# Transposes moved ahead of the scores, PSUM banks dealt out anew, transposed probabilities in two buffers

## The edit

PE's order within a slot becomes: transposes of u-1, scores of u, attention of u-2, all four query and key projections of u+1, values of u+1, output projection of u-2. The transposes go into the banks of the attention (first half) and of the query and key projections (second half); the values and the output projection go into the four banks of the scores. The transposed probabilities have one buffer for each layer. The waits follow the banks: the scores now wait for the output of u-3 to be taken out of PSUM, the first transposes for the low part of the attention output of u-3, and the transposes stand ahead of the scores of the next unit with their wait for the division. On ACT the two copies of transposed probabilities come first in the slot, and normalising a finished block is split in two, its second half behind the second key copy. On DVE the low parts of the attention output are interleaved with the sums, and taking out the output comes ahead of the statistics of layer 1 and of the new key mask. In the last slots the output projection of unit 126 comes ahead of the transposes of unit 127. The arithmetic stays as it was. Blank lines and the ends of the ACT and DVE lists are left out of the diff.

```diff
...
         soft = [sb(f"soft{l}", [P, HALVES, ROW_TILES, HALF_PAIRS, KT, CHUNK]) for l in range(LAYERS)]
-        softT = sb("softT", [P, HALVES, 2, HALF_PAIRS, ROW_TILES, CHUNK])
+        softT = [sb(f"softT{l}", [P, HALVES, 2, HALF_PAIRS, ROW_TILES, CHUNK]) for l in range(LAYERS)]
         top = sb("top", [P, LAYERS, HALVES, SOFTMAXES])
         total = sb("total", [P, LAYERS, HALVES, SOFTMAXES])
         inv_total = sb("inv_total", [P, LAYERS, HALVES, SOFTMAXES])
...
         scores = pb("scores", [P, ROW_TILES, BLK])
-        probsT = scores[:, :, :].rearrange("p (f c) (j r q) -> p f c j r q", f=HALVES, r=ROW_TILES, q=CHUNK)
-        proj = [pb("proj0", [P, BLK]), pb("proj1", [P, BLK])]
-        att = [pb("att0", [P, BLK]), pb("att1_ps", [P, BLK])]
+        att = pb("att", [P, KT, BLK])
+        proj = pb("proj", [P, 2, BLK])
+        probsT = [t[:, :, :].rearrange("p c (j r q) -> p c j r q", r=ROW_TILES, q=CHUNK) for t in (att, proj)]
         stage = res[:, :, :, :].rearrange("p a k t -> p (a k t)")
...
             def project(l, what, m, bank, filled):
                 cols = slice((what * KT + m) * P, (what * KT + m + 1) * P)
-                passes(proj[bank][:, :],
+                passes(proj[:, bank, :],
                        [(w[:, k, cols], c[:, k, :]) for w, c in
                         ((w_in_lo[l], ctx_hi), (w_in_hi[l], ctx_lo), (w_in_hi[l], ctx_hi)) for k in range(KT)],
                        filled)
...
             def project_values(l, half):
                 for j in range(2):
                     tok = slice((2 * half + j) * P, (2 * half + j + 1) * P)
-                    passes(att[half][:, j * CH:(j + 1) * CH],
+                    passes(scores[:, half, j * CH:(j + 1) * CH],
                            [(c[:, k, tok], w[:, k, 2 * CH:3 * CH]) for w, c in
                             ((w_in_lo[l], ctx_hi), (w_in_hi[l], ctx_lo), (w_in_hi[l], ctx_hi)) for k in range(KT)],
                            v_filled if j == 1 else None)
...
                 if m == 0:
-                    if exists(u - 4, UNITS):
-                        pe.wait_ge(w_taken, 2 * u - 7 + bank)
+                    reached(pe, softT_stored, 2 * u - 2)
                 else:
                     pe.wait_ge((k_stored, q_stored)[bank], 2 * u + 1)
...
             def fill_v(u, l, half):
-                if exists(u - 3, UNITS):
-                    pe.wait_ge(o_lo_stored, 2 * u - 5 + half)
+                reached(pe, masked, 2 * u)
                 project_values(l, half)
             def fill_out(u, l, m):
-                if exists(u + 3, UNITS):
-                    pe.wait_ge((k_stored, q_stored)[m], 2 * u + 8)
+                if exists(u + 2, UNITS):
+                    pe.wait_ge(masked, 2 * u + 6)
                 else:
                     pe.wait_ge(w_taken, 2 * u - 1 + m)
                 pe.wait_ge(o_lo_stored, 2 * u + 2)
-                passes(proj[m][:, :],
+                passes(scores[:, 2 + m, :],
                        [(w[:, k, m * P:(m + 1) * P], o[:, k, :]) for w, o in
                         ((w_out_lo[l], o_hi), (w_out_hi[l], o_lo), (w_out_hi[l], o_hi)) for k in range(KT)],
                        w_filled)
...
                 pe.wait_ge(q_stored, 2 * u + 2)
                 pe.wait_ge(k_stored, 2 * u + 2)
-                reached(pe, masked, 2 * u)
-                reached(pe, softT_stored, 2 * u - 2)
+                pe.wait_ge(v_stored, 2 * u + 2)
+                reached(pe, w_taken, 2 * u - 4)
                 pe.sem_inc(pe_waited)
                 for p in range(PAIRS):
                     for g in range(KT):
...
             def transposes(u, l, hf):
                 pe.wait_ge(divided, 2 * u + hf + 1)
-                if exists(u + 1, UNITS):
-                    pe.wait_ge(masked, 2 * u + 4)
+                if hf == 0:
+                    reached(pe, o_lo_stored, 2 * u - 2 if exists(u + 1, UNITS) else 2 * u)
+                elif exists(u + 1, UNITS):
+                    pe.wait_ge(k_stored, 2 * u + 4)
+                    pe.wait_ge(q_stored, 2 * u + 4)
                 else:
                     pe.wait_ge(softT_stored, 2 * u)
                 pe.sem_inc(pe_waited)
                 for pl in range(HALF_PAIRS):
                     for rt in range(ROW_TILES):
                         for c in range(2):
                             qs = slice(c * CHUNK, (c + 1) * CHUNK)
-                            t = nc.tensor.transpose(probsT[:, hf, c, pl, rt, :],
+                            t = nc.tensor.transpose(probsT[hf][:, c, pl, rt, :],
                                                     soft[l][qs, hf, rt, pl].rearrange("p g k -> p (g k)"),
                                                     ident[qs, qs])
                 t.then_inc(probsT_filled, 1)
             def attend(u, l):
                 if exists(u + 2, UNITS):
-                    pe.wait_ge(v_stored, 2 * u + 6)
+                    pe.wait_ge(softT_stored, 2 * u + 3)
                 else:
                     pe.wait_ge(o_lo_stored, 2 * u)
+                    pe.wait_ge(softT_stored, 2 * u + 2)
                 pe.wait_ge(v_moved, 64 * (u + 1))
-                pe.wait_ge(softT_stored, 2 * u + 2)
                 pe.sem_inc(pe_waited)
                 for p in range(PAIRS):
                     for c in range(2):
...
                             keys = slice(g * CHUNK, (g + 1) * CHUNK)
                             for rt in range(ROW_TILES):
                                 d = slice(rt * HEAD_DIM, (rt + 1) * HEAD_DIM)
-                                mm = nc.tensor.matmul(att[g][d, col:col + CHUNK], v_sb[l][keys, p, c, d],
-                                                      softT[keys, p // HALF_PAIRS, c, p % HALF_PAIRS, rt, :],
+                                mm = nc.tensor.matmul(att[d, g, col:col + CHUNK], v_sb[l][keys, p, c, d],
+                                                      softT[l][keys, p // HALF_PAIRS, c, p % HALF_PAIRS, rt, :],
                                                       start=True, stop=True)
                 mm.then_inc(att_filled, 1)
             def pe_block(i):
                 for l in range(LAYERS):
                     u = 2 * i + l
-                    if exists(u, UNITS):
-                        score(u)
+                    if exists(u - 1, UNITS):
+                        for hf in range(HALVES):
+                            transposes(u - 1, 1 - l, hf)
+                    score(u)
                     if exists(u - 2, UNITS):
                         attend(u - 2, l)
                     if exists(u + 1, UNITS):
                         if l == 1:
                             pe.wait_ge(ctx_lo_ready, i + 2)
-                        for bank in range(2):
-                            fill_qk(u + 1, 1 - l, 0, bank)
-                    if exists(u - 1, UNITS):
-                        for hf in range(HALVES):
-                            transposes(u - 1, 1 - l, hf)
-                    if exists(u + 1, UNITS):
-                        for bank in range(2):
-                            fill_qk(u + 1, 1 - l, 1, bank)
+                        for m in range(KT):
+                            for bank in range(2):
+                                fill_qk(u + 1, 1 - l, m, bank)
                         for half in range(HALVES):
                             fill_v(u + 1, 1 - l, half)
                     if exists(u - 2, UNITS):
...
                 pe_block(i)
             with pe.Fori(2, BLOCKS - 1) as i:
                 pe_block(i)
-            for i in range(BLOCKS - 1, BLOCKS + 1):
-                pe_block(i)
+            pe_block(BLOCKS - 1)
+            for l in range(LAYERS):
+                if l == 1:
+                    for hf in range(HALVES):
+                        transposes(UNITS - 1, 1, hf)
+                attend(UNITS - 2 + l, l)
+                for m in range(KT):
+                    fill_out(UNITS - 2 + l, l, m)
         @block.scalar
         def _(act):
...
                 act.wait_ge(k_filled, 2 * u + m + 1)
                 reached(act, scores_filled, u)
-                nc.scalar.activation(k_sb[:, m, :], proj[0][:, :], ACT.Identity,
+                nc.scalar.activation(k_sb[:, m, :], proj[:, 0, :], ACT.Identity,
                                      bias=bias_in[:, l, KT + m:KT + m + 1]).then_inc(k_stored, 1)
             def store_q(u, l, m):
                 act.wait_ge(q_filled, 2 * u + m + 1)
                 reached(act, scores_filled, u)
-                nc.scalar.activation(q_sb[:, m, :], proj[1][:, :], ACT.Identity, bias=bias_q[:, l, m:m + 1],
+                nc.scalar.activation(q_sb[:, m, :], proj[:, 1, :], ACT.Identity, bias=bias_q[:, l, m:m + 1],
                                      scale=SCALE).then_inc(q_stored, 1)
             def store_v(u, half):
...
                 reached(act, v_moved, 64 * u)
                 nc.scalar.activation(v_new[:, 2 * half:2 * half + 2],
```

(112 more changed lines are left out.)

## The computation

```python
def proj(t, W, b):                        # t: (N, C, T)
    t = t.transpose(0, 2, 1) @ W.T + b
    return t.reshape(N, nc, CHUNK, H, Dh)
qh, kh, vh = proj(q, Wq, bq), proj(k, Wk, bk), proj(v, Wv, bv)
scores = einsum('bnqhd,bnkhd->bnhqk', qh, kh) * scale
scores = scores + where(km > 0, 0.0, NEG)
attn = softmax(scores, axis=-1)
out = einsum('bnhqk,bnkhd->bnqhd', attn, vh).reshape(N, T, C)
out = (out @ W_out.T + b_out).transpose(0, 2, 1) * masks
out = out + x
mu, var = mean and variance of out over time
x = (out - mu) * rsqrt(var + EPS)         # then the same with the weights of layer 1
```

## Baseline

| | before |
|---|---|
| device time, median of 3 runs | 2095.23 us (2094.86 to 2097.79) |
| profiled execution, its own time | 2094.93 us |
| its span | 2093.1 us |
| granted TensorE clock, mean over the span | 0.989 |
| PE busy | 2025.5 us (97%) |
| DVE busy | 1600.6 us (76%) |
| POOL busy | 1445.6 us (69%) |
| ACT busy | 1335.6 us (64%) |
| chain that ended last | PE 95%, DVE 2%, issue 1% |
| PE idle before the projections, whole span | 18.2 us, of it 10.8 us for the first low weights |

### Its profile

One profiled execution on the slowest core, in us unless ns is written; L12 is line 12 of the kernel. 1 busy time (PEld: TensorE's weight loads), 2 busy tenths in 40 slices (PEclk: granted clock), 3 DMA queues, 4 the chain that ended last, 5 costly groups with the idle time before them and its releaser, 6 DMA issues.

```text
span 2093.1 us, 104151 instructions
## 1 busy us (share of the span) xinstructions
PE 2025.5 (97%) x44544; PEld 1715.3 (82%) x44544; DVE 1600.6 (76%) x2002; ACT 1335.6 (64%) x1849; POOL 1445.6 (69%) x744
## 2 busy tenths in 40 slices
PE   6989999999999999999999999999999999999993
PEld 5778888888888888888888888888888888888882
DVE  4666877877877877877877877878778778778777
ACT  4555666666666676676676666666666666666654
POOL 4556676676776776676676776777777776776764
PEclk9999999999999999999999999999999999999997
DMA  4232333443432443443343443343333333333323
GB/s 114 65 94 69 101 93 87 114 113 85 114 114 85 111 116 86 108 119 87 105 117 91 105 114 94 105 112 96 105 107 102 103 102 108 103 99 111 103 78 122
DMA packets 246430, 212.31 MB, mean 101 GB/s; under 512 B 48768, under 2 KB 180352, under 8 KB 246400
## 3 DMA queue, kind: packets, MB, share of 16 engines
q1 hardware_dynamic: 246400, 211.88, 36.4%
HBM read 111.16 MB, written 33.55 MB: 69 GB/s over the span
## 4 chain that ended last, share of the span: by engine, by line
PE 95%; DVE 2%; issue 1%; ACT 0%; POOL 0%; DMA 0%; ACTq 0%; DVEq 0%; SPq 0%; POOLq 0%
PE proj L270 53%; PE scores L336 9%; PE att L270 9%; PE att_ps L270 9%; PE scores L352 7%; PE att L373 5%; PE att_ps L373 4%; DVE res L607 0%; DVE stats L614 0%; DMA res<-w_in_t_dram 0%; DVE soft L576 0%; DVE total L588 0%; ACT res L472 0%; DVE o_lo L563 0%; DVE att L599 0%
## 5 line engine op out<-in xcount | busy, mean ns | idle before, releaser
L738 POOL TENSOR_TENSOR soft<-soft,top 128x1024 f32<-128x1024 f32 x256 | 487.8, 1905 | 398.6 <-DVE top L584 398.6
L744 POOL TENSOR_TENSOR soft<-soft,inv_total 128x1024 f32<-128x1024 f32 x256 | 483.5, 1909 | 103.1 <-DVE inv_total L592 103.1
L465 ACT ACTIVATE o_hi<-att,bias_in 128x512 fp32r<-128x512 f32 x128 | 88.1, 688 | 554.9 <-PE att_ps L373 554.9
L576 DVE TENSOR_TENSOR soft<-scores,key_neg 128x1024 f32<-128x1024 f32 x256 | 312.3, 1220 | 110.8 <-PE scores L336 101.9
L588 DVE TENSOR_REDUCE total<-soft 128x16 f32<-128x1024 f32 x256 | 311.2, 1216 | 88.5 <-ACT soft L458 88.5
L270 PE MATMUL proj<-ctx_hi,w_in_lo 128*128 128x512 f32 x1024 | 350.8, 424 | 18.2 <-DVE w_in_lo L670 10.8
L270 PE MATMUL proj<-ctx_hi,w_in_hi 128*128 128x512 f32 x1024 | 323.4, 397 | 0.0
L270 PE MATMUL proj<-ctx_lo,w_in_hi 128*128 128x512 f32 x1024 | 322.8, 396 | 0.0
L584 DVE TENSOR_REDUCE top<-soft 128x16 f32<-128x1024 f32 x256 | 312.4, 1220 | 8.8
L458 ACT ACTIVATE soft<-soft 128x1024 f32<-128x1024 f32 x256 | 269.9, 1054 | 2.3 <-POOL soft L738 2.2
L599 DVE SCALAR_TENSOR_TENSOR masked_out<-proj,bias_out,mask 128x512 f32<-128x512 f32 x128 | 96.1, 751 | 219.2 <-PE proj L270 219.2
(11 more groups left out here) (55 smaller groups left out, 3889.9 us busy)
## 6 DMA issues: line engine op xcount, KB each, us to landing
v<-v_new SPq DMA_DIRECT2D x512, 128.0 KB, 2.5
ctx_raw<-ctx_dram SPq DMA_DIRECT2D x64, 512.0 KB, 6.0
mask<-mask_dram SPq DMA_DIRECT2D x128, 256.0 KB, 3.5
x_raw<-x_dram SPq DMA_DIRECT2D x64, 512.0 KB, 5.1
out_dram<-res SPq DMA_DIRECT2D x64, 512.0 KB, 2.7
key_mask<-mask_dram SPq DMA_DIRECT2D x128, 64.0 KB, 2.7
res<-w_in_t_dram SPq DMA_DIRECT2D x2, 768.0 KB, 6.0
res<-w_out_t_dram SPq DMA_DIRECT2D x2, 256.0 KB, 4.8
```

Source lines behind the costliest of these rows:

```text
L576: nc.vector.tensor_tensor(soft[l][:, hf].rearrange("p r c g k -> p r (c g k)"), scores[:, :, hf * cols:(hf + 1) * cols], key_neg[:, hf].re ...
L738: nc.gpsimd.tensor_tensor(per_softmax(soft[l][:, hf]), per_softmax(soft[l][:, hf]), top[:, l, hf, :].unsqueeze(2).to_broadcast([P, SOFTMAX ...
L744: nc.gpsimd.tensor_tensor(per_softmax(soft[l][:, hf]), per_softmax(soft[l][:, hf]), inv_total[:, l, hf, :].unsqueeze(2).to_broadcast([P, S ...
```

## Timing with the edit

New time over old: 1.0203, so slower.

The kernel became slower: 2138.80 us (median of 4 runs, 2136.94 to 2139.76) against 2095.53 us (4 runs), a ratio of 1.0203 with a 95% interval of 1.0191 to 1.0215. The profiled execution took 2136.94 us, its span is 2134.8 us, 41.7 us longer than the span before.

A forecast was written before the change was run, and what follows sets the result against it. PE, 97% of the span busy, was taken to bound the kernel. Layer 0 slots save 10 us, layer 1 nothing, the end about 2 us, the start zero: 2095 - 12 = 2083 us, range 2068 to 2099 us.

The forecast's parts named there:

- What the switches give back: On PE, transposes moved from between projections to beside the scores: 0.15 us saved per slot, 19 us over 128 slots.
- a new switch between the small matmuls: On PE, between transposes and scores in the new order: 0.05 us of the some 0.2 us of switching stays.
- the wait for the division in layer 1: PE's second transposes wait for POOL's division, ending at about 15.15 us: some 0.15 us per layer 1 slot, eating the saving.
- A slack of 0.4 us: In layer 1, division ending 14.68 us after the scores started, while PE would want it at about 15.1 us.
- the net of the slots of layer 1: Layer 1 slots: the new wait of some 0.15 us eats the switching saving there.
- the gain of layer 0: Layer 0 slots, with no addition on POOL ahead of the divisions, keep the saving: 64 x 0.15 = 10 us.
- The end: Last slots: the output projection moved ahead of the last transposes takes about 2 us off.
- The start: First slots: transposes wait for the first divisions, but PE waited for the context there before; counted as zero.
- The strongest way to a slower kernel: Layer 1's scores-to-divisions chain slips 0.4 us more, switches give back only 0.05 us: 2112 us; chance of slower 0.14.

## Afterwards

### Why the prediction was wrong

The prediction said 2083 us, 12 us faster, with a range of 2068 to 2099; measured were 2138.8 us, 43 us slower. Below, a slot is the time from the start of the scores of one unit to that of the next, as a mean over the 57 units of each layer between unit 11 and unit 124, and the end is what follows the start of the scores of unit 125.

**What the switches give back: right in kind, somewhat small.** The prediction expected 0.15 us per slot from moving the transposes away from between two projections and next to the scores. Slots of layer 0 went from 15.84 to 15.63 us, 0.21 us less. Early in the run, before any residual is added on GpSimd, slots of layer 1 too went from 15.72 to 15.53 us, with the transposes already in their new place. So the new order alone, without the wait, is worth some 0.2 us in either layer. The 0.05 us that the prediction kept back for a new switch between the small matmuls is not seen: 0.21 us is the whole price of the two switches around the transposes (0.57 + 0.56 - 2 x 0.46). By the Trainium skill, "TensorEngine Tiling (Array Packing)", section Key Properties, a change of the tiling mode drains the engine. The trace of the kernel before agrees, with 0.57 us to the transposes and 0.56 us to the pair behind them where 0.46 us is the pace.

**The step that failed: the wait for the division in layer 1.** The prediction saw this wait, named its cause (the second half of the normalisation delays the residual addition, and with it both divisions) and set it at 0.15 us, so that it would just eat the saving. It is 0.83 us: in a slot of layer 1 the second transposes started 15.82 us after the scores and could have started 14.99 us after them. The slots of layer 1 went from 15.72 to 16.44 us. That costs 57 x 0.72 = 41 us net, and this wait is the main cause of the slower kernel: with the normalisation of layer 0 put back in one go, and nothing else, the slots of layer 1 fell from 16.44 to 15.80 us, every wait of TensorE on the division between units 11 and 125 went away, and the kernel took 2100.4 us. With the second half moved one place further, behind the second exponential, it took 2255.9 us. The missing 0.68 us are three small terms:

- 0.44 us: the division was to end 15.15 us after the scores and ended at 15.59. The addition ahead of it was set to start at 9.0 us, which is when the normalisation ended, and started at 9.45 (1017.50 to 1017.95). In the 0.45 us between, the trace shows register operations of GpSimd's sequencer for this addition, whose buffers are rings. That they are the reason is read from the traces, not tested by an edit of its own: two instructions with fixed addresses started 0.08 us after their release. In the kernel before, the addition followed the subtraction with no idle time.
- 0.13 us: from the end of the division to the transposes pass 0.23 us. The prediction's wait of 0.15 us leaves 0.10 us for this (15.15 + 0.10 - 15.1).
- 0.11 us: TensorE was ready at 14.99 us and not at 15.1. The 15.1 was taken from a slot of 15.7 us, without the saving; a faster engine meets the same deadline earlier.

A slack of 0.4 us was thus set against a delay that was judged to a tenth of a microsecond, and the net of the slots of layer 1 was called zero. That does not follow even from the prediction's own numbers: a wait of 0.15 us on top of a slot of 15.7 us that has no saving in it is a loss of 0.15 us, and over 64 slots it would have cancelled the gain of layer 0 (some 2093 us in place of 2083). An error of 0.7 us there weighs 57 times.

**The end: wrong in sign.** The prediction took 2 us off for the output projection moved ahead of the last transposes. From the scores of unit 125 to the end the kernel takes 11.7 us more. With the order of the last transposes put back alone it took 2136.5 us, with an end of 100.1 us against 100.3, so their place gave no gain. With the two low parts of the attention output put back together on VectorE alone it took 2134.0 us, 4.8 us less: split up, the second part waits behind a sum in the last slots, where TensorE has nothing else to do and stood idle for 5.2 us, against 2.3 us with the two together. After this idle time the granted clock was 0.62 of full speed from 2084 to 2090 us, with pairs of matmuls at 0.85 us in place of 0.46; before, it was 1.00 through the corresponding stretch (2037 to 2056). Over the end TensorE is busy for 56.3 us instead of 51.3, with the same work at a mean granted clock of 0.75 instead of 0.84. With the normalisation, the low parts and the last transposes all put back, 4.6 us more than before remain at the end (93.3 us against 88.7). The listed waits there show pauses with no releaser of 8.4 us in all against 5.9 (3.0 us in the attention of unit 125 where 1.6 us stood before), and TensorE is busy for 2.0 us more; why the pauses are longer was not tested.

**The start: as counted.** It was set at zero and is +0.8 us, less than the eight traces differ there among themselves (204.0 to 207.8 us).

**The bounds.** The strongest way to a slower kernel was named with the right mechanism, the slip of the chain in layer 1, and priced at 2112 us for 0.4 us more than expected. The wait was 0.68 us longer, and the end came on top. The price was also low by its own terms: its slot of 15.83 + 0.32 = 16.15 us was held against 15.83 us, but slots of layer 1 take 15.72 us, which gives 64 x (0.43 - 0.05), or 2119 us.

By the Trainium skill, "Perfetto Trace Analysis", section Tensor Engine Instruction (MATMUL, LD_WEIGHTS), the end that a profile gives for a matmul is an estimate. In this trace pairs with a listed length of 0.62 us follow each other at 0.46 us, so the wait was read from starts: 0.67 us of idle time is listed, and 0.83 us was lost.

### What to carry to other kernels

When work moves to an earlier place on the engine that bounds the kernel, follow the chain behind each thing it needs through every engine, with the times between a release and the next start, and compare the slack that is left with the delay: a reorder on another engine that cost next to nothing in the old order (0.2% for the split normalisation alone, with a smaller delay of the addition) can then become the most costly part of the change. Where slack and delay differ by less than the gaps between instructions, widen the range by such a gap times the number of slots. Look at the last slots separately, since with nothing left to overlap, an interleaving that is free in the loop is paid in full.

### What the runs showed of the hardware

- A GpSimd addition whose addresses come from loop registers started 0.45 us after the release of its wait, with some 0.24 us of register operations seen in between; another one, that of x in the kernel before, started after 0.40 us. Behind a busy GpSimd the residual addition followed with no idle time listed (with the normalisation in one go). Two instructions with fixed addresses took 0.08 us: VectorE's maxima to GpSimd's subtraction (1012.71 to 1012.79), and ScalarE's high part of the context to its split (1024.73 to 1024.81 in the kernel before).
- With the second half of the normalisation behind the second exponential, TensorE waited some 2 us in every other slot, and the granted clock fell from 2.4 to 1.2 GHz again and again within the steady part (0.93 to 0.97 in the mean of single stretches). Slots of layer 0 were 0.44 us longer in the mean, though nothing in them waits. With 0.83 us of waiting per such slot, in the changed kernel, it never fell between unit 11 and unit 125.
